# A graph network's message stage: who adds the gathered half for the second pair of each group, VectorE or TensorE

## The edit

With `BY_PE = 3`, pair 1 of each group is handled like pairs 0 and 2: DVE adds its gathered half, ScalarE's silu reads and writes the rows in SBUF, and PE's two identity matmuls of this pair are gone. Pair 3 stays with PE. The counts of the semaphore `v_in` go from two to three a group.

```diff
+        BY_PE = SG - 1
...
                         pe.wait_ge(apart, before.n * SG + q + 1)
-                        if p % 2:
+                        if q == BY_PE:
                             pe.wait_ge(silu_in, before.n * SG + q + 1)
                         else:
-                            pe.wait_ge(v_in, before.n * (SG // 2) + q // 2 + 1)
-                    if p % 2:
+                            pe.wait_ge(v_in, before.n * BY_PE + q + 1)
+                    if p == BY_PE:
                         got_rows(pe, t, p)
...
-                        last = TE.matmul(near_c[:, p % 2, k * DIM:(k + 1) * DIM], rows, m.tab_c[:, bass.ds(at, DIM)], start=True, stop=p % 2 == 0)
-                        if p % 2:
+                        last = TE.matmul(near_c[:, p % 2, k * DIM:(k + 1) * DIM], rows, m.tab_c[:, bass.ds(at, DIM)], start=True, stop=p != BY_PE)
+                        if p == BY_PE:
                             last = TE.matmul(near_c[:, p % 2, k * DIM:(k + 1) * DIM], m.ident[:, :], far_rows(t, p)[:, k, XB:XW],
                                              start=False, stop=True)
...
-                    if p % 2:
+                    if p == BY_PE:
                         act.wait_ge(near_in, t.n * SG + p + 1)
                         keep_node_term(t, p)
                         AC.activation(rows, near_c[:, p % 2, :].rearrange("p (k d) -> p k d", d=DIM), ACT.Silu).then_inc(silu_in, 1)
                     else:
-                        act.wait_ge(v_in, t.n * (SG // 2) + p // 2 + 1)
+                        act.wait_ge(v_in, t.n * BY_PE + p + 1)
                         keep_node_term(t, p)
                         AC.activation(rows, rows, ACT.Silu).then_inc(silu_in, 1)
...
-                    if p % 2 == 0:
+                    if p != BY_PE:
                         rows = far_rows(t, p)[:, :, XB:XW]
                         V.tensor_tensor(rows, rows, near_c[:, p % 2, :].rearrange("p (k d) -> p k d", d=DIM), ALU.add).then_inc(v_in, 1)
```

## The program it belongs to

```python
h = jnp.maximum(_layernorm(x, axis=-1), 0.0)
row, col = (edges[0], edges[1])                 # src, dst of 100000 edges
x_tangent = logmap0(x)
x_local_tangent = logmap(x[row], x[col])
cat = jnp.concatenate([x_tangent[row], x_tangent[col], distances], axis=-1)
h = jax.nn.silu(cat @ att_w1 + att_b1)
att = jax.nn.sigmoid(h @ att_w2 + att_b2) * edge_mask
agg = jax.ops.segment_sum(x_local_tangent * att, row, num_segments=N) / NORM_FACTOR
```

## Baseline

| | before |
|---|---|
| median of 3 runs | 3750.6 us (3740.38 to 3752.38) |
| the profiled execution's own time | 3751.25 us |
| its span | 3749.5 us |
| PE busy | 2906.6 us, 78% of the span |
| PEld busy | 2357.9 us, 63% |
| DVE busy | 3387.0 us, 90% |
| ACT busy | 2200.4 us, 59% |
| POOL busy | 2017.3 us, 54% |

### Its profile

How to read it: one execution, slowest core, us unless ns; L and a number is a source line. 1 busy time by engine, 2 the same in 40 slices (tenths; PEclk the granted TensorE clock), 3 DMA queues, 4 the chain that set the end, 5 groups by cost and what they waited for, 6 DMA issues and landing times. The chain is left out here.

```text
span 3749.5 us, 55662 instructions
## 1 busy us (share of the span) xinstructions
PE 2906.6 (78%) x12662; PEld 2357.9 (63%) x12662; DVE 3387.0 (90%) x9121; ACT 2200.4 (59%) x5962; POOL 2017.3 (54%) x2404
## 2 busy tenths in 40 slices
PE   3545454487877877887847799999999999999685
PEld 2434343366656665666636578888888888888574
DVE  8999999599999999999976489999999999999877
ACT  3225544255555555555547477777777777777477
POOL 1000000477777777777700377777777777777200
PEclk9867776699899999999968899999999999999898
DMA  2111000688888888788835577666666666666361
GB/s 58 42 55 47 15 28 14 215 248 245 248 247 243 246 246 245 242 250 249 247 105 153 156 198 199 191 189 190 191 192 186 190 193 188 190 191 192 76 125 55
DMA packets 295231, 635.63 MB, mean 170 GB/s; under 512 B 78196, under 2 KB 147122, under 8 KB 294656
## 3 DMA queue, kind: packets, MB, share of 16 engines
q0 software_dynamic: 141312, 463.96, 42.7%
q1 hardware_dynamic: 153602, 168.11, 15.9%
HBM read 587.26 MB, written 44.65 MB: 169 GB/s over the span
## 5 line engine op out<-in xcount | busy, mean ns | idle before, releaser
L2407 POOL DMA_INDIRECT area<-d_xr,col x880 | 900.3, 1023 | 497.2 <-DMA col<-by_src_edge_cols 232.9
L1970 POOL DMA_INDIRECT low<-d_qv,col x516 | 541.3, 1049 | 172.0 <-issue 156.4
L2500 PE MATMUL ms_near_a<-low,ms_hotT 128*128 x1760 | 531.7, 383 | 47.2 <-issue 25.9
L2501 PE MATMUL ms_near_c<-tab_c,ms_hotT 128*128 x1760 | 525.5, 380 | 0.0
L2016 PE MATMUL at_out<-at_pv,at_hot 128*128 128x264 f32 x1760 | 515.0, 418 | 4.5 <-DVE area L2182 2.8
L1996 PE MATMUL at_kx<-area,tab_c 128*128 x1760 | 486.3, 403 | 29.5 <-issue 24.1
L1970 POOL DMA_INDIRECT tab_c<-d_qv,col x352 | 370.1, 1052 | 107.2 <-issue 107.2
L1996 PEld LDWEIGHTS at_kx<-area,tab_c 128*128 128x128 f32 x1760 | 354.8, 203 | 94.6 <-issue 32.7
L2500 PEld LDWEIGHTS ms_near_a<-low,ms_hotT 128*128 128x128 f32 x1760 | 328.5, 189 | 115.6 <-issue 69.8
L2520 PE MATMUL ms_out<-ms_more,ms_hot 128*128 128x257 f32 x1408 | 368.4, 385 | 10.9 <-DVE ms_hot L2634 6.9
L2016 PEld LDWEIGHTS at_out<-at_pv,at_hot 128*128 128x128 f32 x1760 | 334.1, 202 | 66.6 <-issue 11.6
(11 more groups left out here) (366 smaller groups left out, 6413.0 us busy)
## 6 DMA issues: line engine op xcount, KB each, us to landing
tab_c<-by_dst_marks SPq DMA_DIRECT2D x110, 512.0 KB, 5.6
ms_near_no<-by_src_near SPq DMA_DIRECT2D x110, 224.0 KB, 4.0
area<-d_xr,col POOLq DMA_INDIRECT x880
d_qv<-low SPq DMA_DIRECT2D x10, 1120.0 KB, 5.0
low<-d_qv,col POOLq DMA_INDIRECT x528, 4.1
d_xr<-mid_hm SPq DMA_DIRECT2D x5, 1128.8 KB, 6.1
tab_c<-d_qv,col POOLq DMA_INDIRECT x352, 4.0
first_x<-in_x_dram SPq DMA_DIRECT2D x5, 1120.0 KB
```

What stands on the lines that cost most here:

```text
L1970: pool.indirect_dma_start(out=ring[t.slot][:, k, :], out_offset=None, in_=m.d_qv, in_offset=bass.IndirectOffsetOnAxis(ap=col[:, t.h, k, 0: ...
L2407: pool.indirect_dma_start(out=far_rows(t, p)[:, k, :], out_offset=None, in_=m.d_xr, in_offset=bass.IndirectOffsetOnAxis(ap=col[:, t.h, SPA ...
L2500: TE.matmul(near_a[:, (SPAN * p + k) % 4, 0:TW], rows, m.tab_a[:, bass.ds(at, TW)], start=True, stop=True)
L2501: last = TE.matmul(near_c[:, p % 2, k * DIM:(k + 1) * DIM], rows, m.tab_c[:, bass.ds(at, DIM)], start=True, stop=p % 2 == 0)
```

## Timing with the edit

Change in run time: +7.3%.

The changed kernel takes 4021.9 us, median of 8 runs (4016.0 to 4026.4), against 3749.5 us before: a ratio of 1.073, with a 95% interval of 1.0718 to 1.0741. That is 272 us slower, where +29 us was forecast, and far outside the range of 3762 to 3797 us.

A forecast was written before the change was run, and what follows sets the result against it. The prediction took DVE as the only bound in the message stage: 12.63 - 0.34 + 0.60 = 12.89 us a group, so +0.26 us times 110 groups is +29 us, giving 3778 us, range 3762 to 3797 us.

The forecast's parts named there:

- ScalarE's reading SBUF in place of PSUM for this silu is off the path: Message stage, silu of pair 1: ScalarE reads SBUF instead of PSUM, which was counted as off the path.
- the wait of DVE for ScalarE would vanish: Message stage: DVE's added operation comes before this wait, behind the window's chain; if the wait stays, 14 us more.
- DVE would be the only bound: Message stage: DVE needs 12.89 us a group against about 11.2 for PE, so DVE alone sets the time.
- 0.60 us more work a group: DVE in the message stage: one more L2613 a group, with the next instruction starting 0.60 us after it.
- 0.34 us of named waits given back: DVE's waits for PE and ScalarE, 32.4 us in 1200 us: 0.34 us a group, the most that can be returned.
- +0.26 us a group: Message stage: DVE goes from 12.63 to 12.89 us a group; times 110 groups, +29 us.
- PE, with only 11.2 us of work a group, has room to spare: PE in the message stage: 56 matmul records less 4, at 0.215 us, need about 11.2 us a group.
- The rival named in the prediction: Message stage: DVE's waits for PE hide 0.6 us a group in listed durations; about 3740 us; chance of faster 0.07.

## Review

### Why the prediction was wrong

The measured loss is 272 us (3749.5 to 4021.9), and its main cause is where the silu of pair 1 gets its release, not how much work was moved. With that release made late in the kernel before, and no operation moved, it took 3969.3 us (one run), 222 us more than before. With the same work moved but pair 1 left to PE, and pair 3 given to DVE, it took 3766.5 us, 19 us more.

- **That ScalarE's reading SBUF in place of PSUM for this silu is off the path.** This is the step that failed. The change was put at nothing by what the silu reads, and its duration hardly changes (627 for 589 ns); but what releases it changed too, and that was left out. The silu of pair 1 is the last thing ahead of ScalarE's chain in its order of work. Before, PE released it while DVE was still in its angle chain; after, it waits for an addition that DVE issues behind that chain. ScalarE's first table load moved from 0.49 us before to 3.24 us after the start of DVE's last chain operation, 3.73 us, and so in 38 of the 39 windows from 2300 to 3500 us. ScalarE's sequence from there (four table loads of 1.28 us, its functions, the squares and the silu of pair 2) has no slack in it: from the first load to the silu of pair 2 it takes 7.35 us before (3012.45 to 3019.80) and after (3004.16 to 3011.51). So all of it came later.

- **That the wait of DVE for ScalarE would vanish, because DVE's added operation comes before it.** It grew from 0.25 to 2.47 us a window. The added 0.60 us on DVE's side is real, but ScalarE's side had moved by 3.73 us and wasn't followed. A second wait, 0.84 us a window for ScalarE's roots, was new. Both stand in the kernel with the late release alone, at 99.6 and 34.6 us in 41 windows.

- **That DVE would be the only bound: 0.60 us more work a group, 0.34 us of named waits given back, so +0.26 us a group and +29 us.** This was nearly right of a kernel other than the changed one. Where pair 1 stays with PE and pair 3 goes to DVE, DVE is busy 1178.9 of 1200 us and the kernel is 19 us slower. A window of two groups gained 0.34 us there (25.67 for 25.33) where the sum gave 0.52. Of DVE's named waits, 27.7 of 32.4 us in the stretch went (the 4.7 us before the accumulator's add stayed), and its busy time grew by 0.92 us a window and not by 1.20, since the records of its other operations are slightly shorter (the attention reduction 420 for 424 ns). In the changed kernel DVE was idle 194.3 of 1200 us.

- **That PE, with only 11.2 us of work a group, has room to spare.** It has, and that became a cost. PE now stood for 3.4 us in each window (134.6 us, 40 times) until the silu of pair 3 had freed its half of the PSUM tile, and was then in most windows granted the lower of its two clock levels, 1.2 GHz for 2.4: 0.50 in the 5.3 us behind one such pause, and 0.90 for 1.00 in the mean. Its late products made DVE wait in turn, 30.6 us of the 1200. With repeated matmuls that take up the pause the kernel took 3952.1 us, 70 us less, at 0.98. The Trainium skill says in "TensorE: Matmul & The Clock Gate", section "What's actually happening", that the clock is gated by how busy the engine has been recently; by that rule less work for PE can mean slower work, and the traces agree (a granted clock of 0.90 with PE busy 1022.6 of 1200 us, 1.00 with 1175.2).

- **The rival named in the prediction** was that DVE's waits for PE are larger than the trace names, because part of them hides in the durations of DVE's operations: 0.6 us a group, and about 3740 us. It did not occur. Where pair 1 stays with PE, at most the shorter records just named can be such a gain, 0.28 us a window or 0.14 us a group. Its price does not follow from its own terms either: +0.26 - 0.60 us a group, times 110, is 37 us faster, about 3713 us. What did occur, a late release that runs through ScalarE to PE and back to DVE, was not among the rivals considered. Where DVE does pair 1's work before its angle chain, with all work as changed, the kernel took 3825.4 us: 196 us of the loss is a matter of position on one engine. What remained there is DVE's added work and again PE standing, 2.6 us a window, with a granted clock of 0.95.

The 272 us divide like this. The late release alone cost 222 us, and DVE's idle time is then already that of the changed kernel, 4.94 and 4.95 us a window. The other 50 us go with DVE's busy time, 25.62 us a window for 24.32: nothing is given back for the moved work there, as the waits for PE and ScalarE that it would have absorbed (about 0.6 us a window) have grown. Where the release stays early they are given back, and the same work costs 19 us. The lower clock, about 70 us, lies inside the idle time and is not to be added; what it costs in the kernel with the late release alone, where the granted clock was 0.97, was not measured.

### What to carry to other kernels

When an operation moves from one engine to another, look at its release before its duration: list what the new engine does ahead of it in program order, and what stands behind the operation that it releases. Here a silu released 3.7 us later a window held up a sequence on a third engine that had no slack, and that alone cost 222 us. If one of several equal pieces must move, try the one whose consumer has time: pair 3 moved cost 19 us, pair 1 moved cost 272 us.

### What was not expected of the hardware

- Extra matmuls made the kernel faster. A pause of PE of about 3 us once a window was in most windows followed by pairs of matmul records of 1.06 us in place of 0.59 us, in the changed kernel and, after 2.6 us, in the one with pair 1 ahead of the chain. It was not so each time: with the late release alone PE also paused for 3.0 us a window, and the granted clock of the stretch was 0.97. Before the change, where PE was busy 1175.2 of 1200 us, it was 1.00.
- A table load of ScalarE took 1283 ns, every time, and the next activation started 1.29 us after the load did (3004.16 to 3005.45). The Trainium skill, in "ScalarE: Activation LUTs", section "What ACT_TABLE_LOAD costs", has the same 1283 ns and adds about 1380 ns for a drain at each switch; no such drain shows ahead of the loads here, where the first starts 0.02 us after the silu before it ends (3003.52 + 0.62 to 3004.16), and the measurement decides.
